# State space and cross attention of a two-layer decoder: phase sums ahead of the low-rank work, weights added by an identity product, triangles on ScalarE, a new order of the cross turns

**Profile.** How to read it: one execution, slowest core, us unless ns; L and a number is a source line. 1 busy time by engine, 2 the same in 40 slices (tenths; PEclk the granted TensorE clock), 3 DMA queues, 4 the chain that set the end, 5 groups by cost and what they waited for, 6 DMA issues and landing times. The chain is left out here.

```text
span 754.0 us, 13407 instructions
## 1 busy us (share of the span) xinstructions
PE 661.1 (88%) x5200; PEld 543.8 (72%) x5200; DVE 399.2 (53%) x1053; ACT 291.9 (39%) x586; POOL 196.9 (26%) x280
## 2 busy tenths in 40 slices
PE   3495988899998799997899977899998899999997
PEld 2263557788777688887576656788887788888886
DVE  3449574355555565553566634367556654444443
ACT  2443324444544433322344434444453432323331
POOL 8306142035434600002001020035426511111110
PEclk9755697999999999998899988899999999999999
DMA  7900001000000101000000011000000001111100
GB/s 189 216 1 0 0 0 43 2 1 2 1 1 1 44 21 43 22 1 2 1 2 2 2 48 38 1 2 1 2 1 1 1 1 45 54 53 51 51 2 28
DMA packets 23469, 18.44 MB, mean 24 GB/s; under 512 B 5576, under 2 KB 20208, under 8 KB 23408
## 3 DMA queue, kind: packets, MB, share of 16 engines
q1 hardware_dynamic: 23408, 17.60, 8.4%
HBM read 16.68 MB, written 0.52 MB: 23 GB/s over the span
## 5 line engine op out<-in xcount | busy, mean ns | idle before, releaser
L2181 ACT ACTIVATE sb_ca_kt<-bank 128x512 f32<-128x512 f32 x75 | 44.8, 598 | 120.5 <-PE bank L2092 120.2
L2105 PEld LDWEIGHTS bank<-sb_ff_down,sb_ca_o 128*128 128x128 f32 x768 | 88.1, 192 | 1.2
L2105 PE MATMUL bank<-sb_ff_down,sb_ca_o 128*128 128x128 f32 x768 | 88.5, 275 | 0.0
L2092 PE MATMUL bank<-sb_ff_xt_high,sb_ff_low 128*128 128x512 f32 x192 | 79.0, 411 | 5.0 <-DVE sb_ca_o L2260 2.6
L2260 DVE TENSOR_TENSOR sb_ca_o<-sb_ca_kt,bank 128x512 f32<-128x512 f32 x75 | 51.2, 686 | 56.7 <-ACT sb_ca_kt L2181 56.1
L2092 PE MATMUL bank<-sb_ff_xt_high,sb_ff_high 128*128 128x512 f32 x192 | 76.2, 397 | 0.0
L2092 PE MATMUL bank<-sb_ff_xt_low,sb_ff_high 128*128 128x512 f32 x192 | 76.1, 396 | 0.0
L1075 PE MATMUL bank<-sb_ca_vo,sb_ca_pt 128*128 128x130 f32 (+1 forms) x512 | 69.3, 280 | 4.0 <-DVE sb_ca_o L1333 2.7
L1075 PEld LDWEIGHTS bank<-sb_ca_vo,sb_ca_pt 128*128 128x128 f32 (+1 forms) x512 | 63.8, 190 | 9.5 <-DVE sb_ca_o L1333 5.4
L1291 DVE TENSOR_REDUCE sb_ca_m<-bank 128x4 f32<-128x512 f32 (+1 forms) x64 | 40.6, 677 | 40.6 <-PE bank L1029 40.6
L2267 DVE SCALAR_TENSOR_TENSOR sb_x<-bank,sb_ff_cw,sb_x 128x128 f32<-128x128 f32 x128 | 36.1, 345 | 43.3 <-PE bank L2105 43.3
(11 more groups left out here) (359 smaller groups left out, 1251.4 us busy)
## 6 DMA issues: line engine op xcount, KB each, us to landing
sb_ff_w<-in_L_ffn_w_dram SPq DMA_DIRECT2D x8, 256.0 KB, 2.8
sb_ff_gate_up<-in_L_ffn_w_gate_dram SPq DMA_DIRECT2D x8, 256.0 KB, 2.7
sb_ff_gate_up<-in_L_ffn_w_up_dram SPq DMA_DIRECT2D x8, 256.0 KB, 3.0
sb_ff_down<-in_L_ffn_w_down_dram SPq DMA_DIRECT2D x8, 256.0 KB, 3.8
sb_ff_w<-in_L_ffn_w_dram SPq DMA_DIRECT2D x8, 128.0 KB, 2.9
sb_x<-in_x_dram SPq DMA_DIRECT2D x1, 512.0 KB
sb_c_q<-in_L_xattn_w_q_dram SPq DMA_DIRECT2D x1, 512.0 KB, 4.7
sb_c_o<-in_L_xattn_w_out_dram SPq DMA_DIRECT2D x1, 512.0 KB, 7.7
```

The costliest lines, as they stand in the source:

```text
L2092: mm = nc.tensor.matmul(ps[k % BK][:, :], wp[p][:, g, t * P:(t + 1) * P], xs[xp][:, cols], start=(q == 0), stop=(q == 2))
L2105: mm = nc.tensor.matmul(y_ps[n][:, b * D:(b + 1) * D], h[n][:, t, b * P:(b + 1) * P], down[p][:, t, :], start=(t == 0), stop=(t == FT - 1))
L2181: nc.scalar.activation(s[i % BK][:, :], gate_ps[i % BK][:, :], ACT.Silu).then_inc(act_done, 1)
```

**Starting point.**

| | us |
|---|---|
| median of 3 runs (lowest, highest) | 756.19 (755.89, 756.93) |
| the profiled execution: its time | 755.75 |
| its span (first to last instruction) | 754.0 |
| PE, PEld busy | 661.1 (88%), 543.8 |
| DVE, ACT, POOL busy | 399.2 (53%), 291.9 (39%), 196.9 (26%) |
| mean granted TensorE clock | 0.929 of full |

**Task.**

```python
x = x + ssm(layernorm(x))                       # layer 0: state space
x = x + cross(layernorm(x), ctx)                # layer 0: cross attention, 16 heads of 64
x = x + experts(layernorm(x))                   # layer 0: 8 experts, two largest kept
x = x + self_attention(layernorm(x))            # layer 1: with distance biases per head
x = x + cross_lora(layernorm(x), ctx)           # layer 1: cross attention
x = x + experts(layernorm(x))                   # layer 1
# inside ssm:
phase = cumsum(angles * DT_mean, axis=1)        # over the positions
B, C = rope_pairs(B, phase), rope_pairs(C, phase)   # needs sin and cos of the phase
h = decay * h + input; y = h @ C                # recurrence over the positions, 4 heads
# inside cross_lora, for each of q, k, v, o:
t @ W + t @ down @ up * (alpha / RANK)          # RANK = 32, so W + down @ up * alpha / RANK serves
```

**Modification.**

- In state_space_project PE computes the phase sums and the shift before fold.tensor_transposes; ACT does fold.scalar_transposes after Sin and Silu.
- alpha now scales the transposed down matrices (self.alpha is alpha / RANK, made on ACT). For each half PE first multiplies the identity by the weights into the bank and adds the low-rank product onto it; ACT copies the bank back over the weights. POOL's additions and the buffers "scaled" are gone.
- In state_space_mix ACT makes the triangles, four products of 128x128 a turn, and all loops are unrolled.
- The bias tables are made on POOL in layer 0's feed-forward stage, after its last split.
- In the cross turns of both layers the feed-forward transpose goes with x_transpose into other columns of bank 0 (both are released and copied as one use where both exist), ahead of outputs 3; max_transpose comes after outputs 3; DVE does normalise 0 before split_max, and ffn.vector_apply before normalise 1 and 2.

```diff
@@ FoldLowRank @@
             if k >= 4:
-                pe.wait_ge(self.prod_scaled, k - 3)
+                pe.wait_ge(self.folded, k - 3)
+            nc.tensor.matmul(ps[0:rows, :], pg.ident[0:rows, 0:rows], dst, start=True, stop=False)
             if c != "o":
                 mm = nc.tensor.matmul(ps[0:rows, :], self.down_t[c][:, 0:rows], w["up"][c][:, 512 * h:512 * (h + 1)],
-                                      start=True, stop=True)
+                                      start=False, stop=True)
...
-            if k >= 2:
-                act.wait_ge(self.folded, k - 1)
-            nc.scalar.activation(self.scaled[k % 2][0:rows, :], self.prod_ps[k % 4][0:rows, :], ACT.Identity,
-                                 scale=w["alpha"][0:rows, m:m + 1]).then_inc(self.prod_scaled, 1)
+            nc.scalar.copy(dst, self.prod_ps[k % 4][0:rows, :]).then_inc(self.folded, 1)
...
-    def gpsimd_sums(self, pool):
-        for k, m, c, h, rows, dst in self.halves():
-            pool.wait_ge(self.prod_scaled, k + 1)
-            self.pg.nc.gpsimd.tensor_tensor(dst, dst, self.scaled[k % 2][0:rows, :], ALU.add).then_inc(self.folded, 1)
@@ state_space_mix, scalar @@
+            def triangle_decays(n, p):
+                if n >= 2:
+                    act.wait_ge(lg_ready, n - 1)
+                for h in range(SH):
+                    nc.scalar.mul(rl[p][:, h, :], upper[:, :], logd[:, n, h:h + 1]).then_inc(rl_in, 1)
...
                 if ahead:
                     exp(j + 2, p)
+                    if j + 4 < NB:
+                        triangle_decays(j + 4, p)
@@ cross_attention @@
-            if j >= 2:
-                turn.append(("f", j - 2, 1))
+            if j >= 2 and j + 3 >= NB:
+                turn.insert(6, ("f", j - 2, 0))
...
+        for j in range(2, NB - 3):
+            count["f", j - 2, 0] = count["x", j + 3, 0]
...
+                if n >= 5:
+                    ffn.tensor_transpose(pe, n - 5, proj[0][:, P:2 * P], proj_ready)
...
-                if j + 3 < NB:
-                    x_transpose(j + 3)
+                x_transpose(j + 3)
+                outputs(j, 3)
                 max_transpose(n)
-                outputs(j, 3)
                 outputs(j, 4)
...
-                if j >= 2:
-                    free_bank(("f", j - 2, 1))
-                    ffn.tensor_transpose(pe, j - 2, proj[1][:, 0:P], proj_ready)
...
+                normalise(j, 0)
                 split_max(n)
-                for g in range(3):
-                    normalise(j, g)
                 if j >= 2:
                     ffn.vector_apply(dve, j - 2)
+                for g in range(1, 3):
+                    normalise(j, g)
@@ FeedForward.gpsimd @@
+        else:
+
+            for c in range(NCH):
+                alibi_chunk(self.pg, c, self.alibi_done)
```

More of the change, by code:

```diff
@@ L274, in __init__ @@
         self.down_t = {n: sb(f"down_t_{n}", [RANK, INNER if n == "o" else P]) for n in "qkvo"}
-        self.scaled = [sb(f"scaled{p}", [P, 512]) for p in range(2)]
+        self.alpha = sb("alpha", [P, 4])
         self.img2, self.wq_t = self.w["img2"], self.w["wq_t"]
@@ L480, in _ @@
                              start=True, stop=True).then_inc(shifted, 1)
+            fold.tensor_transposes(pe, zx_copied)
             fold.tensor_products(pe, small_copied)
@@ L505, in _ @@
             nc.scalar.activation(sz[:, :, :], zx[:, :, 0:DI], ACT.Silu).then_inc(silu_done, 1)
+            fold.scalar_transposes(act)
             fold.scalar_products(act)
@@ L620, in state_space_mix @@
         block = ctx.enter_context(nc.Block())
[L622 to L628, removed]
         @block.gpsimd
         def _(pool):
-            def copy_bc(n, p):
-                nc.gpsimd.tensor_copy(bcs[p][:, 0:2 * NS], br[:, n].rearrange("p k n -> p (k n)")).then_inc(bc_in, 1)
-                nc.gpsimd.tensor_copy(bcs[p][:, 2 * NS:], br[:, n, 0, :]).then_inc(bc_in, 1)
-            for p in range(2):
-                copy_bc(p, p)
-            with pool.Fori(1, NB // 2) as i:
-                for p in range(2):
-                    pool.wait_ge(bct_ready, 4 * i + 2 * p - 2)
-                    copy_bc(2 * i + p, p)
-            for c in range(NCH // 2, NCH):
-                alibi_chunk(pg, c, alibi_done)
+            for n in range(NB):
+                if n >= 2:
+                    pool.wait_ge(bct_ready, 2 * n - 2)
+                nc.gpsimd.tensor_copy(bcs[n % 2][:, 0:2 * NS], br[:, n].rearrange("p k n -> p (k n)")).then_inc(bc_in, 1)
+                nc.gpsimd.tensor_copy(bcs[n % 2][:, 2 * NS:], br[:, n, 0, :]).then_inc(bc_in, 1)
         @block.tensor
@@ L692, in turn @@
                 mm.then_inc(o_ready, 1)
-            turns(pe, turn)
+            for j in range(NB):
+                turn(j, j % 2, j + 2 < NB, j + 1 < NB)
         @block.scalar
@@ L704, in exp @@
                 nc.scalar.activation(e[p][:, :, :].rearrange("p h l -> p (h l)"), lg_ps[p][:, :], ACT.Exp).then_inc(e_done, 1)
+            def triangle_decays(n, p):
+                if n >= 2:
+                    act.wait_ge(lg_ready, n - 1)
+                for h in range(SH):
+                    nc.scalar.mul(rl[p][:, h, :], upper[:, :], logd[:, n, h:h + 1]).then_inc(rl_in, 1)
+            for n in range(2):
+                triangle_decays(n, n)
             for n in range(2):
@@ L708, in _ @@
                 exp(n, n)
+            for n in range(2, 4):
+                triangle_decays(n, n % 2)
             def turn(j, p, ahead, nxt):
@@ L716, in turn @@
                     exp(j + 2, p)
-            turns(act, turn)
+                    if j + 4 < NB:
+                        triangle_decays(j + 4, p)
+            for j in range(NB):
+                turn(j, j % 2, j + 2 < NB, j + 1 < NB)
         @block.vector
@@ L744, in _ @@
             for n in range(2):
-                triangle_decays(n, n)
-            for n in range(2):
                 weigh_x(n, n)
@@ L767, in turn @@
                 V.tensor_tensor(pg.x[:, j, :], out_ps[p][:, 0:D], pg.x[:, j, :], ALU.add).then_inc(x_done, 1)
-            turns(dve, turn)
+            for j in range(NB):
+                turn(j, j % 2, j + 2 < NB, j + 1 < NB)
 def cross_weights(pg, layer, cross0_ctx):
@@ L1244, in _ @@
                     copy_k(ahead, 1)
[L1245 to L1246 removed]
+                copy_xt(j + 3)
                 copy_max(n)
```

72 lines of the change are left out of this document (36 added, 36 removed).

**Effect.** Run time went down by 1.5%.

The changed kernel takes 745.3 us (median of four runs, 743.76 to 746.05) against 756.08: a ratio of 0.9853, interval 0.9835 to 0.9871. The forecast was 748, range 730 to 753. The total came out well, but its terms did not: three of them were off by 2.6 to 3.5 us, in both directions. The profiled execution took 744.88 us with a span of 743.2.

The account below looks back on a forecast made before the run. No engine full in projection, so a chain with waits; PE nearly full in cross attention. Span 754.0 + 5.9 - 1.5 + 0.7 - 13.0 = 746.1, plus 1.75 and 0.44, gives 748.3, said as 748; 80% range 730 to 753.

Parts of the forecast that it names:

- 1, VectorE: Projection stage: with phases first, VectorE resumes near 34.2 instead of 48.36, is done near 50 and no longer ends the stage.
- 2, the new end of the projection stage: Projection stage: PE's added identity products at the low clock end it at 78.5 instead of 72.63, +5.9 us.
- a lost wait: Cross turns: rival that one of their two waits stays, 6.3 us less gain, 754.6 us; chance 0.08.
- 3, the mixing: Mixing turns: triangles off VectorE and loops unrolled save 0.2 us in six turns and 0.3 at the edges, -1.5 us.
- the fast rival: Projection products: the clock rises in them, the stage ends near 66.0, mixing starts at the high clock, 731.6 us; chance 0.25.
- 4, the tables: First feed-forward stage: bias tables on GpSimd slow VectorE's router chain, which PE waits for, +0.7 us.
- the estimate of 5 us: Router chain: by the skill page's rule, each of eight two-input steps could wait a whole table product.
- the rival that took the time over 756: Router chain: tables stretch VectorE's two-input steps 3.5-fold, costing 10.3 us, 757.9 us; chance 0.05.
- 5, the cross turns: Cross-attention turns, both layers: PE's waits for ScalarE's key and value copies go, -13.0 us, bounds 6 and 15.
- No copy or row maximum took the place of the waits: Cross turns: failure sign, that a value copy or row maximum replaces the two removed waits.
- the 0.5 us put down for the last turn of layer 1: Layer 1's last cross turn has no q projection, so PE waits for VectorE's row maxima and 0.5 us of saving is lost.

Follow-up runs that it names:

- 5: Changed kernel with each 32-row low-rank product replaced by a second identity product, the low-rank part left out: 730.08 us (0.9666).
- 9: Changed kernel with the low-rank factors padded with zeros to 128 rows, same products and results: 727.04 us (0.9612).
- the second kernel: The kernel before with all of the change but the new cross turns: 760.84 us (1.0061).
- the first experiment: The kernel before with the new cross turns alone, both layers, state space and tables untouched: 736.43 us against 754.7 (0.9755).
- 11: Changed kernel with max_transpose in front of outputs 3 again, the feed-forward transpose still beside the input transpose: 753.64 us (0.9977).
- 12: The kernel before with all of the change except the cross turns, of which only the swap of max_transpose and outputs 3 is made: 751.87 us (0.9973).
- the seventh kernel: Changed kernel with the triangle product back on VectorE, loops still unrolled: 746.41 us (0.9875).
- the eighth: Changed kernel with the triangle product back on VectorE and the mixing turns back in hardware loops: 745.2 us (0.9868).
- 10: Changed kernel without identity products, VectorE adding the products onto the weights, low-rank factors padded with zeros to 128 rows: 721.34 us (0.9548).
- the third: Changed kernel without its eight identity products, VectorE adding each product onto the weights instead of ScalarE's copies: 727.57 us (0.9668).

**Why the prediction was right in sum, point by point.**

**1, VectorE.** Right: resumed at 34.20 (forecast 34.2), its last instruction ended at 49.83 (near 50), and it no longer ends the stage. That 34.2 came out to the tenth is luck: the working, 32.45 + 1.2, gives 33.65, and nothing is said of the rest. In the trace the product ends at 33.90, but VectorE first waits 1.30 us for an exponential of ScalarE and does two small steps from 33.86 (L544, L545).

**2, the new end of the projection stage.** Mechanism right, size too small: +9.2 us for +5.9. The step "for o the identity takes 1.8 and the low-rank part 1.8 ... Sum 28.7 us" took the record from a run of 32-row products, 0.9 us. Where PE alternates between identity and low-rank products a record takes 0.99, so 31.6 us; the last DMA came 0.55 us later. That is 2.9 and 0.5 of the 3.3 us missed. The clock stayed low, as taken, and for the reason given (32-row products); experiments 5 and 9 show that. Slips in the working change nothing: 47.2 for 47.31, 23.3 for 23.7 us left at 5 us in, 6.3 for 6.2 us of a lost wait.

**3, the mixing.** -5.0 us for -1.5, and most of it by a cause that the term doesn't have. By PE's groups: the stage's entry 1.5 us shorter (from the stage's start to the first y product 9.27 us before, 7.74 after), the first turn 2.3 us (5.83 to 3.56: the clock, already high), six turns 1.6, less 0.4 at the end. Only the six turns are near the term, 1.6 for 1.2; of their 0.27 us each 0.08 belongs to VectorE's triangle product, and the loops' instructions were the greater part. The rest hangs on when the clock rises: the second kernel, with the same mixing, gained nothing in this stage, and the first, with the mixing of the kernel before, gained 1.7 us. Why it rose when it did, the runs don't settle; a busier PE ahead of it, as in the fast rival, is not shown, since the first kernel had the idle PE of before and its clock rose 6 us into the stage too.

**4, the tables.** Right that it is small: 0.33 us of 0.7. In the changed kernel three steps of the router beside the tables were longer than without them (L2245 took 776 ns for 684, L2249 288 for 195, L2250 422 for 282), 0.32 us in all, and the two-input L2246 was not (692 for 694). The Trainium skill's rule that such pairs block each other fully ("SBUF — State Buffer", "Who interferes with whom") showed in no step of several tenths beside the tables; the estimate of 5 us, and the rival that took the time over 756, are out. Beside GpSimd's additions, which have two inputs and take 1.3 to 1.45 us, it fits: in the kernel before, two-input steps of 0.42 us took 1.4 to 1.5, and one (L590, at 64.22) took 3.93.

**5, the cross turns.** -15.6 us (8.9 + 6.7) for -13.0, beyond the stated upper end of 15. The step "Sum: 3.5 + 3.4 + 3.5 + 2.8" took the idle column as the price of a wait. A wait of 0.56 us cost 0.67 a turn (experiments 11 and 12). The feed-forward transpose's own time was taken as unchanged, "its own 0.2 to 0.3 us of PE stays"; behind another transpose it costs 0.11 (182.75 to 182.86 from one start to the next), so that with its wait of 0.57 to 0.68 us 0.9 to 1.0 went. No copy or row maximum took the place of the waits; the 0.5 us put down for the last turn of layer 1 did come, as two waits of 0.25 and 0.35 for the row maxima.

The turns were worth more than 15.6: with the same turns layer 1's cross stage was 7.8 us shorter than before in the first and the seventh kernel and 8.5 to 8.6 in six others (6.6 in the eighth), for 6.7 here. In the changed kernel the clock was at 0.72 in the first 35 us of that stage, 0.78 before and in the first experiment.

**Not in the sum.** The experts of layer 0 won 1.4 us and self attention lost 1.9, with the same instructions. In the kernel before, the clock dropped to 0.66 in 260 to 265 and not in the changed one. The experts' gain goes with the place of the feed-forward transpose: ten of the eleven kernels that moved it won 1.3 to 1.7 us there, the first experiment among them, and the two that left it (2 and 12) won nothing. By what way is open. Self attention (mean clock 0.93 before, 0.90 after) does not follow any part: with the same code it took 0.0 to 1.9 us more than before in all kernels but the eleventh, and 4.5 there. Why the clock drops where it does, the runs don't settle; comparisons of single stages here carry up to 5 us of it in the mixing and some 2 to 4 in self attention and layer 1's cross stage.

Together, the tables within the experts' part, 9.2 - 5.0 - 15.6 - 1.4 + 1.9 = -10.9; the spans differ by 10.8. Too little loss in term 2 and too little gain in 3 and 5 nearly cancelled, and about half of what made up for term 2 was the mixing's clock: that the time fell 3 us from the forecast is in part luck.

**What to carry to other kernels.**

Ask of each part of a bundled change what it does alone: here the cross turns gave 16 us (18 by the time), and the identity products cost 17, in a stage where the engine spared by them was no longer the one that ended it. Work moved onto PE costs twice as much at the low clock, and in this stage products of 32 rows kept it low however busy PE was; padding them with zero rows cut 31.6 us to 15.8, and 13.95 to 9.4. A stage that gains at its start may owe it to the clock: look at a second kernel with the same code in it before a change gets the credit. A wait shown as 0.56 us in the idle column was worth 0.67 when it went; price it by the distance between starts with and without.

**What was not expected of the hardware.**

- PE fully busy with 32-row products, alone (sixteen records, 13.95 us) or alternating with 96 and 128 rows (31.6 us), stayed at the 1.2 GHz level; with 128 rows the level of 2.4 GHz came 3.1, 3.7 and 4.7 us after the first product (5, 9 and 10). Full rows alone don't settle it: the mixing's short products of 64 and 128 rows kept PE busy for 7.70 of 8.00 us in the second kernel, at 0.50.
- 32-row and 128-row products in turn took 0.99 us a record at the low level; 32-row ones alone 0.87, full-row ones 0.86 to 0.93. In turn, the weight loads of a pair start only with the pair's own products (49.66 and 49.66) and idle 1.50 us before the next, in this timeline of the changed kernel; alone, in the third, a load runs during the product ahead of its own (at 47.92 for the one at 48.77).

```profile
49.66 0.50 PEld L323 LDWEIGHTS bank<-sb_c_up_q,sb_fl_down_t_q 32*128 32x128 f32 x2 [1.50 <-issue]
51.66 0.50 PEld L321 LDWEIGHTS bank<-sb_c_q,sb_ident 128*128 128x128 f32 x2 [1.50 <-issue]
```

- A clock that had risen in the products fell again behind them, at the short products and waits with which the mixing starts. In the ninth kernel PE was busy 2.10 of 4.00 us in 62 to 66, the clock fell at about 67, and the first turn took 6.00 us against 3.49 later.
